# Reordering the first group of a split-precision outer-product matmul: products ahead of rests, low passes two units behind

### What is the reference?

```python
B, FIELD, H_PREV, H_NEXT = (2048, 128, 128, 256)   # r_x0, r_x: [2048, 128] float32
outer = x0[:, :, None] * x[:, None, :]
out = jnp.einsum('bfp,ofp->bo', outer, W) + b
return out[:, :, None]
```

### What does the change do?

On VectorE the products of units 0, 1 and 2 now come before the rest of unit 0, and from unit 9 on the product of unit u+3 follows the rest of unit u. On TensorE, from unit 4 on, the low pass of unit u-2 stands between the two high passes of unit u; the last two low passes end the group. The weights of the eight chunks come in four loads of two chunks and are split in four steps of two chunks. The first load of weights is now first on ScalarE's queue, where x of unit 0 was; x of unit 0 is second on SyncE's queue. The other three loads follow units 2, 7 and 8 on SyncE's queue. The counts of the semaphores follow from that.

```diff
@@ -45,11 +45,10 @@
          + [(j, HALF, BATCH) for j in range(PIECE)]
          + [(j, HALF, BATCH) for j in range(PIECE, CHUNKS)])
 
-FIRST_STEPS = [(0, 1), (1, 2), (2, PIECE)]
-FIRST_LOADS = [(0, 2), (2, PIECE)]
-SECOND_PIECE = 2 * PIECE
+
+PAIR = 2
+PAIRS = CHUNKS // PAIR
 FIRST_PIECE_DONE = 4 * PIECE
-SPLIT_SECOND = SECOND_PIECE - 3
 WARM_UP = 16
 
@@ -62,7 +61,7 @@
 def splits_ready(g, j):
 
-    return len(FIRST_STEPS) + g * PIECES + j // PIECE
+    return PAIRS + (g - 1) * PIECES + j // PIECE + 1
 
 def slot_free(u):
@@ -95,7 +94,7 @@
     acc = nc.alloc_psum_tensor("acc", [P, HALVES, BATCH], f32)
 
-    first_w_loaded = [nc.alloc_semaphore(f"first_w{i}_loaded") for i in range(len(FIRST_LOADS))]
+    first_w_loaded = [nc.alloc_semaphore(f"first_w{i}_loaded") for i in range(PAIRS)]
 
     unit_loaded = [nc.alloc_semaphore(f"unit{u}_loaded") for u in range(len(UNITS))]
     unit_loads = [2 if j == 0 else 1 for j, _, _ in UNITS]
@@ -133,8 +132,8 @@
             queue.dma_start(to, rows[first // width, j:j + P, :]).then_inc(unit_loaded[u], DMA)
 
         def load_first_w(queue, i):
-            j0, j1 = FIRST_LOADS[i]
-            queue.dma_start(w_raw[:, 0, j0:j1], w_first[i]).then_inc(first_w_loaded[i], DMA)
+            slot, j = divmod(i * PAIR, PIECE)
+            queue.dma_start(w_raw[:, slot, j:j + PAIR], w_first[i]).then_inc(first_w_loaded[i], DMA)
 
         @block.sync
         def _(sync):
@@ -152,12 +151,13 @@
             for u, (j, first, last) in enumerate(UNITS):
                 if j == 0:
                     load_unit(sync, x0_rot[:, 0, first:last], x0_quarters, x0_halves, u)
-                if u > 0:
-                    load_unit(sync, x_rot[:, j, first:last], x_quarters, x_halves, u)
-                if u == 0:
-                    load_first_w(sync, 0)
+                load_unit(sync, x_rot[:, j, first:last], x_quarters, x_halves, u)
+                if u == 2:
+                    load_first_w(sync, 1)
                 if u == 2 * PIECE - 1:
-                    load_w(0, 1)
+                    load_first_w(sync, 2)
+                if u == 2 * PIECE:
+                    load_first_w(sync, 3)
             load_x0(1, 1)
             sync.dma_start(bias[:], bias_cols[:, :]).then_inc(bias_loaded, DMA)
 
@@ -207,7 +207,7 @@
 
                 slot = (j + 1) // PIECE % PIECES
 
-                act.wait_ge(w_loaded[slot], DMA * (g + 1))
+                act.wait_ge(w_loaded[slot], DMA * (g + (j + 1) // CHUNKS))
 
                 act.wait_ge(chunk_multiplied, steps_done(g, j - PIECE))
                 round_w(0, PIECE, slot)
@@ -219,20 +219,28 @@
                         next_wh(g, j)
 
-            load_unit(act, x_rot[:, 0, 0:NB], x_quarters, x_halves, 0)
-            load_first_w(act, 1)
-            for u, (j, first, last) in enumerate(UNITS):
-                if u < len(FIRST_STEPS):
-                    act.wait_ge(first_w_loaded[u // 2], DMA)
-                    round_w(*FIRST_STEPS[u], 0)
+            def round_pair(i):
+                act.wait_ge(first_w_loaded[i], DMA)
+                slot, j = divmod(i * PAIR, PIECE)
+                round_w(j, j + PAIR, slot)
+
+            def round_unit(u):
+                j, first, last = UNITS[u]
                 act.wait_ge(z_ready, u + 1)
                 if slot_free(u):
                     act.wait_ge(chunk_multiplied, slot_free(u))
                 nc.scalar.copy(zh[:, j % RING, first:last], z[:, j % RING, first:last]).then_inc(zh_ready, 1)
-                if u == SPLIT_SECOND:
-
-                    act.wait_ge(w_loaded[1], DMA)
-                    round_w(0, PIECE, 1)
+
+            load_first_w(act, 0)
+            round_pair(0)
+            for u in range(len(UNITS)):
+                round_unit(u)
+                if u == 2:
+                    round_pair(1)
+                if u == 2 * PIECE - 1:
+                    round_pair(2)
+                if u == 2 * PIECE + 2:
+                    round_pair(3)
 
             act.wait_ge(w_loaded[0], DMA)
             act.wait_ge(chunk_multiplied, FIRST_PIECE_DONE)
@@ -318,25 +326,44 @@
                         next_wl(g, j)
 
-            for u in range(len(UNITS)):
-                if u == 0:
-                    unit_product(0)
-                if u < len(FIRST_STEPS):
-                    dve.wait_ge(wh_ready, u + 1)
-                    w_rest(*FIRST_STEPS[u], 0)
-                if u == 0:
-                    unit_rest(0)
-                    unit_product(1)
-                    continue
-                if u < len(UNITS) - 1:
-                    unit_product(u + 1)
-                else:
+            def pair_rest(i):
+                dve.wait_ge(wh_ready, i + 1)
+                slot, j = divmod(i * PAIR, PIECE)
+                w_rest(j, j + PAIR, slot)
+
+
+            pair_rest(0)
+            unit_product(0)
+            unit_product(1)
+            unit_product(2)
+            unit_rest(0)
+            unit_rest(1)
+            unit_product(3)
+            pair_rest(1)
+            unit_product(4)
+            unit_product(5)
+            unit_rest(2)
+            unit_product(6)
+            unit_rest(3)
+            unit_product(7)
+            unit_rest(4)
+            unit_product(8)
+            unit_rest(5)
+            pair_rest(2)
+            unit_rest(6)
+            unit_product(9)
+            unit_rest(7)
+            unit_product(10)
+            unit_rest(8)
+            unit_product(11)
+            pair_rest(3)
+            for u in range(9, len(UNITS)):
+                unit_rest(u)
+                if u + 3 < len(UNITS):
+                    unit_product(u + 3)
+                elif u + 3 == len(UNITS):
                     dve.wait_ge(x0_loaded[1], DMA)
                     outer_product(1, 0, 1)
-                unit_rest(u)
-                if u == SPLIT_SECOND:
-                    dve.wait_ge(wh_ready, splits_ready(0, PIECE))
-                    w_rest(0, PIECE, 1)
             next_wl(0, CHUNKS - 1)
 
@@ -399,40 +426,46 @@
                                  start=True, stop=True)
 
-            def unit_high(u, w_step):
-
+            def unit_pass(w, zz, u, start=False):
                 j, first, last = UNITS[u]
-                blocks = range(first // NB, last // NB)
-                pe.wait_ge(zh_ready, u + 1)
-                if w_step:
-                    pe.wait_ge(wh_ready, w_step)
-                for h in range(HALVES):
-                    for n in blocks:
-                        product(wh, zh, j, h, n, start=(j == 0))
-                if w_step:
-                    pe.wait_ge(wl_ready, w_step)
-                for h in range(HALVES):
-                    for n in blocks:
-                        product(wl, zh, j, h, n)
-
-            def unit_low(u):
-                j, first, last = UNITS[u]
-                pe.wait_ge(zl_ready, u + 1)
                 for h in range(HALVES):
                     for n in range(first // NB, last // NB):
-                        done = product(wh, zl, j, h, n)
-                done.then_inc(chunk_multiplied, 1)
-
-            for u in range(len(UNITS)):
-                if u < len(FIRST_STEPS):
-                    unit_high(u, u + 1)
-                elif u == SECOND_PIECE:
-                    unit_high(u, splits_ready(0, PIECE))
-                else:
-                    unit_high(u, 0)
-                if u > 0:
-                    unit_low(u - 1)
-            unit_low(len(UNITS) - 1)
+                        done = product(w, zz, j, h, n, start=start)
+                return done
+
+            def high_wh(u):
+
+                pe.wait_ge(zh_ready, u + 1)
+                if u in (0, 2, 2 * PIECE, 2 * PIECE + 2):
+                    pe.wait_ge(wh_ready, UNITS[u][0] // PAIR + 1)
+                unit_pass(wh, zh, u, start=(UNITS[u][0] == 0))
+
+            def high_wl(u):
+                if u in (0, 2, 2 * PIECE, 2 * PIECE + 2):
+                    pe.wait_ge(wl_ready, UNITS[u][0] // PAIR + 1)
+                unit_pass(wl, zh, u)
+
+            def low(u):
+                pe.wait_ge(zl_ready, u + 1)
+                unit_pass(wh, zl, u).then_inc(chunk_multiplied, 1)
+
+            high_wh(0)
+            high_wl(0)
+            high_wh(1)
+            high_wl(1)
+            low(0)
+            high_wh(2)
+            low(1)
+            high_wl(2)
+            high_wh(3)
+            high_wl(3)
+
+            for u in range(4, len(UNITS)):
+                high_wh(u)
+                low(u - 2)
+                high_wl(u)
+            low(len(UNITS) - 2)
+            low(len(UNITS) - 1)
 
             with pe.Fori(1, GROUPS - 1, 2) as g:
                 for j in range(CHUNKS):
@@ -469,7 +502,7 @@
     w_pieces = np.ascontiguousarray(
         w_diag.reshape(GROUPS * PIECES, PIECE, P, H_NEXT).transpose(0, 2, 1, 3))
     w_first = np.ascontiguousarray(
-        w_diag.reshape(-1, 2, P, H_NEXT)[:PIECE // 2].transpose(0, 2, 1, 3))
```

(1 more changed line is left out.)

### What does the profiler show before the change?

One profiled execution on the slowest core, in us unless ns is written; L12 is line 12 of the kernel. 1 busy time (PEld: TensorE's weight loads), 2 busy tenths in 40 slices (PEclk: granted clock), 3 DMA queues, 4 the chain that ended last, 5 costly groups with the idle time before them and its releaser, 6 DMA issues.

```text
span 710.5 us, 7749 instructions
## 1 busy us (share of the span) xinstructions
PE 703.0 (99%) x3088; PEld 578.3 (81%) x3088; DVE 612.5 (86%) x319; ACT 281.9 (40%) x179; POOL 0.2 (0%) x4
## 2 busy tenths in 40 slices
PE   8999999999999999999999999999999999999997
PEld 5788888888888888888888888888888888888885
DVE  7999999889888888888888889888888988888851
ACT  4454444433443343334334433443344334334421
POOL 0000000000000000000000000000000000000000
PEclk9999999999999999999999999999999999999999
DMA  9920202011020200202012010020101202000003
GB/s 348 362 90 30 89 13 77 30 50 68 30 84 4 89 30 30 89 0 89 30 30 89 17 71 30 30 89 30 59 30 35 83 30 69 20 30 0 1 1 118
DMA packets 11528, 44.16 MB, mean 62 GB/s; under 512 B 1408, under 2 KB 1408, under 8 KB 9600
## 3 DMA queue, kind: packets, MB, share of 16 engines
q1 hardware_dynamic: 10656, 42.47, 17.1%
q10 hardware_dynamic: 864, 1.57, 0.7%
HBM read 41.94 MB, written 2.10 MB: 62 GB/s over the span
## 4 chain that ended last, share of the span: by engine, by line
PE 97%; DVE 2%; DMA 1%; ACT 0%; issue 0%; SPq 0%
PE acc L365 97%; DVE z L284 1%; DVE zl L293 1%; DMA w_raw<-w_first 1%; ACT zh L231 0%; DVE wl L299 0%; DVE x_rot L357 0%; ACT wh L195 0%; SPq L133 0%
## 5 line engine op out<-in xcount | busy, mean ns | idle before, releaser
L204 ACT CAST zh<-z 128x2048 fp32r<-128x2048 f32 x120 | 229.9, 1916 | 382.6 <-PE acc L365 355.1
L275 DVE TENSOR_TENSOR zl<-z,zh 128x2048 fp32r<-128x2048 f32 x120 | 274.8, 2290 | 73.5 <-ACT zh L204 73.4
L365 PE MATMUL acc<-zh,wh 128*128 128x512 f32 x1024 | 275.9, 390 | 1.4 <-ACT zh L231 1.4
L365 PE MATMUL acc<-zh,wl 128*128 128x512 f32 x1024 | 275.4, 389 | 0.0
L267 DVE TENSOR_TENSOR z<-x_rot 128x2048 f32<-128x2048 f32 x120 | 274.2, 2285 | 0.0
L365 PE MATMUL acc<-zl,wh 128*128 128x512 f32 x1024 | 255.8, 389 | 0.0
L365 PEld LDWEIGHTS acc<-zh,wh 128*128 128x128 f32 x1024 | 191.9, 188 | 42.4 <-ACT zh L231 2.6
L365 PEld LDWEIGHTS acc<-zh,wl 128*128 128x128 f32 x1024 | 192.3, 188 | 40.1
L365 PEld LDWEIGHTS acc<-zl,wh 128*128 128x128 f32 x1024 | 192.2, 188 | 40.0
L299 DVE TENSOR_TENSOR wl<-w_raw,wh 128x1024 fp32r<-128x1024 f32 (+2 forms) x34 | 39.3, 1156 | 0.9 <-ACT wh L195 0.9
L195 ACT CAST wh<-w_raw 128x1024 fp32r<-128x1024 f32 (+2 forms) x34 | 33.9, 997 | 2.6 <-DMA w_raw<-w_first 2.6
(11 more groups left out here) (2 smaller groups left out, 0.2 us busy)
## 6 DMA issues: line engine op xcount, KB each, us to landing
w_raw<-w_pieces SPq DMA_DIRECT2D x31, 512.0 KB, 3.3
x_rot<-x_rows SPq DMA_DIRECT2D x15, 1024.0 KB, 4.8
x_rot<-x_halves SPq DMA_DIRECT2D x13, 512.0 KB, 12.5
x_rot<-x_quarters SPq DMA_DIRECT2D x9, 256.0 KB, 5.4
out_t<-x_rot ACTq DMA_DIRECT2D x4, 256.0 KB, 3.4
out_t<-x_rot SPq DMA_DIRECT2D x4, 256.0 KB, 3.6
x_rot<-x_quarters ACTq DMA_DIRECT2D x1, 256.0 KB, 3.2
w_raw<-w_first SPq DMA_DIRECT2D x1, 256.0 KB, 4.3
```

The lines of the kernel that those rows point to most:

```text
L204: nc.scalar.copy(zh[:, j % RING, :], z[:, j % RING, :]).then_inc(zh_ready, 1)
L275: nc.vector.tensor_tensor(zl[:, j % RING, :], z[:, j % RING, :], zh[:, j % RING, :].bitcast(f32), ALU.subtract).then_inc(zl_ready, 1)
L365: return nc.tensor.matmul(acc[:, h, cols(n)], wj, zz[:, j % RING, cols(n)], start=start, stop=stop)
```

### How long did it take before?

| what | value |
|---|---|
| time, median of 3 runs | 712.41 us (712.39 to 712.51) |
| profiled execution, its own time | 712.56 us |
| its span | 710.5 us |
| TensorE matmul busy | 703.0 us, 99% of the span |
| TensorE weight loads busy | 578.3 us, 81% |
| VectorE busy | 612.5 us, 86% |
| ScalarE busy | 281.9 us, 40% |
| granted clock of TensorE | 0.999 of full speed |
| chain that ended last | TensorE 97%, VectorE 2%, DMA 1% |
| TensorE waiting for zh of a unit, whole span | 1.4 us in 3 waits, longest 0.7 us |

### Did it help?

New time over old: 0.9972, so close to no change.

The changed kernel takes 710.42 us (median of 11 runs, 710.06 to 710.95) against 712.42 us of the kernel before (11 runs, 712.26 to 712.78). The ratio is 0.9972, 95% interval 0.9964 to 0.9979, so the kernel is faster by 0.28%, some 2.0 us. The prediction was 710.6 us.

What follows compares the result with a forecast made beforehand. TensorE was taken to bound the kernel, with only its start able to shrink. Of 2.5 us lost there 1.9 come back: 712.4 - 1.9 = 710.5, stated as 710.6 us, range 709.9 to 711.6.

Steps and rivals of the forecast that it cites:

- The bottleneck: Whole kernel: TensorE never idles in the steady state, 443 matmuls in 100 us; only its start can shrink.
- The mechanism: First group: each product on VectorE waits behind the rest before it, zh is late; 2.5 us lost, 1.9 gained.
- The start: Start of the kernel: product of unit 0 at about 5.1 us, first matmul at 6.45 us instead of 6.49.
- The weight of the first matmul: Start of the kernel: first matmul moves little; if 1 us later, with old waits in new places, about 713.9 us.
- The prediction's slower case: First eight units: x lands about 6 us, VectorE stays behind TensorE, about 713.9 us; chance of slower 0.03.
- The end: After the start of the kernel: nothing later gives the time back, since TensorE stays full.

### Why was the prediction right?

The changed kernel took 710.42 us where 710.6 was predicted, and 712.42 before. The bottleneck and the mechanism were right. The time of the first matmul and the weight given to it were wrong. The net gain in the first group of chunks came out 0.4 us smaller than forecast, and the end of the kernel gave an unforeseen 0.6 us. These two nearly cancel, so the closeness of the total is in part luck.

In the first group, the first eight of 128 chunks, the work is cut into units. For each, VectorE forms a product z, ScalarE rounds it to zh, VectorE forms the rest zl, and TensorE uses zh twice and zl once.

- **The bottleneck was right.** It was said that TensorE is full in the steady state and that only its start can shrink. Both traces show 443 matmuls from 300 to 400 us, and from the second group to the last bias addition both take 653.00 us (705.55 - 52.55 and 704.07 - 51.07). What was gained in the first group reached the end whole.
- **The mechanism was right, its net size too large.** It was said that 2.5 us are lost in the first group since each product on VectorE stands behind the rest before it, and that 1.9 us come back. The 192 matmuls of the group need 43.5 us at the steady pace; they took 46.06 us before and 44.00 after, so the loss fell from 2.5 to 0.5 us. But part of that is a later start. The second group, which is what the rest of the kernel follows, began 1.48 us earlier (51.07 for 52.55), 0.4 less than the 1.9 forecast. With VectorE's order of before put back alone the kernel took 712.21 us and its second group began at 52.89 us. VectorE's lead, the products put two to three units ahead of the rests, is the main cause of the measured outcome: without it 1.8 of the 2.0 us are gone.
- **The start was wrong.** It was said that the product of unit 0 can start at about 5.1 us and the first matmul at 6.45 us. The product started at 5.67 and the matmul at 7.07. x was there at about 4.9 us; VectorE was held by the rest of the first weight pair, which the new order puts ahead and which waited for its rounding (4.42 to 5.04 us) and then ran from 5.07 on. The step that failed took the landing of the data for the start of the product and left out what stands ahead on the same engine. The Trainium skill ("Perfetto Trace Analysis", section "Tensor Engine Instruction (MATMUL, LD_WEIGHTS)") says that ScalarE and VectorE take their instructions strictly first in, first out, while TensorE can reorder to a limited extent; the trace agrees for VectorE, as the product of unit 0 starts 0.60 us behind the operation ahead of it, with x there before either. The sum was also a little short: 5.1 + 0.69 + 0.61 is 6.40, not 6.45, and from the start of the product to the matmul the trace shows 1.40 us, not 1.30.
- **The weight of the first matmul was wrong too, at less cost.** The prediction's slower case, 713.9 us, for which it gave no sum, let a late first matmul carry through to the end. With the product of unit 0 moved ahead of the weight pair the first matmul came at 6.14 us, 0.93 us earlier, and the kernel took 710.39 us, the same time. The second group moved by 0.26 us, just as VectorE's product of unit 11 did (20.98 for 21.25 us). Up to there VectorE sets the pace; an early TensorE only waits later, and the group then takes 44.67 us instead of 44.00. So of the 0.4 us that were missing at the second group, at most about 0.26 are VectorE's late start.
- **The end was missed.** It was said that nothing later gives time back. The last store landed 3.1 us after its issue for 3.8, and the end of the kernel became 0.62 us shorter. Without that the kernel would have taken about 711.0 us, 0.4 above the forecast.

The parts of the change, by runs that put the others back. The loads and pairs of weights alone gave 711.50 us, 1.0 us better than the kernel before beside them, 0.65 of it at the end of the kernel and 0.35 in the first group. VectorE's order on top of them gave another 0.8 us (710.72). TensorE's late low pass on top of both gave another 0.3 (710.42), hardly more than the spread of the runs. TensorE's order without VectorE's lead cost 0.7 us (712.21 against 711.50), and TensorE's weight loads waited for zh six times, 3.8 us in all, instead of twice, 2.1 us. The reading that fits is that a low pass pushed back pulls the need for the next zh forward, and zh was the late one. So VectorE's lead is worth 0.8 us without TensorE's order and 1.8 us with it, and in the first group it is the largest part either way. Over the whole kernel, though, the loads and pairs alone bring 1.0 us, no less than the lead does without TensorE's order. The new orders with the old loads were not tried.

Open is why the last stores land faster. It is tied to the loads: with two early loads on ScalarE's queue again, and all else as changed, the end stayed short (4.29 us), and in the kernel before with x of unit 0 on SyncE's queue it stayed long (4.92 us). Whether the number of loads, their sizes or the place of the tensors in memory does it was not tried.

### What carries over to other kernels?

When a producer engine does two steps per tile with another engine's step between them, put a few first steps ahead before the first second step, and let the consumer ask for the second result as late as it can; do the first before the second: here the deferral alone cost 0.7 us, and with the lead it gave 0.3 us at most. Find what sets the pace of the start from the order of each engine's own queue, not from landings alone: an instruction that waits holds all behind it. To price lost time on TensorE, count matmul starts over a stretch against the steady pace; idle time alone showed 1.4 of 2.5 us. And compare where the steady part begins, not when the first matmul starts: 0.93 us at the first matmul was worth 0.26 us there.

### What did the runs show of the hardware that was not expected?

- The same eight stores of 256 KB at the end, issued by unchanged code, took a median of 3.4 and 3.6 us to land on the two queues in both kernels with the old loads and 3.0 and 3.1 us in all six with the new ones, though the loads in question had ended some 690 us earlier. The place of the loads on the queues is not the cause; whether their number, their sizes or the place of the tensors in memory is, is open.
- A wait of TensorE costs more than its idle time. In the kernel with VectorE's order of before, the matmuls after the 0.77 us wait start at 8.96 us and the next group of two at 9.53, 0.57 us for two where 0.45 is the pace, so some 0.12 us more are lost after it.
